# Reading the token rows of the scatter from GpSimd's queue instead of SyncE's, in a fused attention and expert kernel

## What was changed

The row loads of tiles 4 to 15 leave SyncE's order of instructions. GpSimd issues them itself: after the fourth scatter of tile t (k = 3), it waits until all six scatters of tile t - 1 have landed and then reads the rows of tile t + 3 into the buffer that they freed. A second set of semaphores, `r_late`, counts these loads. The loads of the first four tiles stay with SyncE.

```diff
+        r_late = [a.sem(f"d_r_late{i}") for i in range(XR)]
...
             def rows(t):
-
-                wait(sp, sent[t % XR], 16 * TOPK * (t // XR))
                 sp.dma_start(xr[:, t % XR], io.xd[NBX * BT + t * TT:NBX * BT + (t + 1) * TT, :])\
                     .then_inc(r_in[t % XR], 16)
...
             for u in range(NSH):
                 for e in experts_at(u):
                     weights(e)
-                if XR + u < NT:
-                    rows(XR + u)
...
             def scatter(t, k):
-                if k == 0:
-                    pool.wait_ge(r_in[t % XR], 16 * (t // XR) + 16)
+                if k == 0 and t < XR:
+                    pool.wait_ge(r_in[t], 16)
+                elif k == 0:
+                    pool.wait_ge(r_late[t % XR], 16 * (t // XR))
                 nc.gpsimd.indirect_dma_start(io.xd, bass.IndirectOffsetOnAxis(g.idx[:, t, k:k + 1], 0),
                                              xr[:, t % XR], None).then_inc(sent[t % XR], 16)
...
+            def rows(t):
+
+                pool.wait_ge(sent[t % XR], 16 * TOPK * (t // XR))
+                pool.dma_start(xr[:, t % XR], io.xd[NBX * BT + t * TT:NBX * BT + (t + 1) * TT, :])\
+                    .then_inc(r_late[t % XR], 16)
+
             for t, k in SENDS:
                 scatter(t, k)
+                if k == TOPK // 2 and XR <= t - 1 + XR < NT:
+                    rows(t - 1 + XR)
```

## What the kernel has to compute

```python
scores = jax.nn.sigmoid(x @ gate_w)
# two of four groups are masked out, then:
_, selected_experts = jax.lax.top_k(masked_scores, K)          # K = 6 of E = 32
weights = jnp.take_along_axis(original_scores, selected_experts, axis=-1)
weights = weights / jnp.sum(weights, axis=-1, keepdims=True)
xs = x_exp[sort_idx]                                            # token rows grouped by expert
g = jax.lax.ragged_dot(xs, w_gate, group_sizes)
u = jax.lax.ragged_dot(xs, w_up, group_sizes)
d = jax.lax.ragged_dot(jax.nn.silu(g) * u, w_down, group_sizes)
expert_out = jnp.sum(out * weights[..., None], axis=1)
shared = jax.nn.silu(x @ sw_gate) * (x @ sw_up) @ sw_down
return (expert_out + shared).reshape(B, S, H)
```

## Where the time went without the edit

| | us |
|---|---|
| median of 3 runs | 4458.01 |
| lowest, highest | 4454.43, 4459.38 |
| span of the profiled execution | 4505.4 |
| PE busy in the span | 3831.0 (85%) |
| DVE busy | 3457.5 (77%) |
| POOL busy | 2745.0 (61%) |
| ACT busy | 2418.6 (54%) |

### One profiled run, no edit

One profiled execution on the slowest core, in us unless ns is written; L12 is line 12 of the kernel. 1 busy time (PEld: TensorE's weight loads), 2 busy tenths in 40 slices (PEclk: granted clock), 3 DMA queues, 4 the chain that ended last, 5 costly groups with the idle time before them and its releaser, 6 DMA issues. The chain is left out here.

```text
span 4505.4 us, 102740 instructions
## 1 busy us (share of the span) xinstructions
PE 3831.0 (85%) x34578; PEld 2946.1 (65%) x34578; DVE 3457.5 (77%) x5405; ACT 2418.6 (54%) x4087; POOL 2745.0 (61%) x2148
## 2 busy tenths in 40 slices
PE   5659999999999999999997825892199999999945
PEld 3427777767777777777776813782167777777734
DVE  4658888878888887888885236645789999999957
ACT  4625555555555555555554014441168888888833
POOL 5667877767767776777871244345635555655532
PEclk8879999999999999999999957996599999999956
DMA  6257778868878787788774537764345545455410
GB/s 247 106 125 164 166 169 175 167 149 171 165 165 166 164 168 160 159 171 176 165 158 115 173 111 191 182 167 118 111 127 132 129 132 129 132 127 133 112 33 26
DMA packets 1236085, 657.20 MB, mean 146 GB/s; under 512 B 1087825, under 2 KB 1162449, under 8 KB 1230654
## 3 DMA queue, kind: packets, MB, share of 16 engines
q1 hardware_dynamic: 1218654, 606.60, 58.4%
q0 software_dynamic: 9216, 22.03, 1.7%
q10 hardware_dynamic: 7760, 22.55, 1.4%
HBM read 187.16 MB, written 142.34 MB: 73 GB/s over the span
## 5 line engine op out<-in xcount | busy, mean ns | idle before, releaser
L113 PE MATMUL a_pa<-a_pTh,a_ch 125*128 125x224 f16 x3072 | 798.3, 260 | 24.1 <-issue 12.4
L2024 POOL TENSOR_TENSOR b_pTl<-b_pe,b_pTh 125x1344 f16<-125x1344 f32 x192 | 539.8, 2812 | 427.6 <-ACT b_pTh L2083 393.5
L115 PE MATMUL a_pa<-a_pTh,a_cl 125*128 125x224 f16 x3072 | 797.6, 260 | 0.0
L114 PE MATMUL a_pa<-a_pTl,a_ch 125*128 125x224 f16 x3072 | 797.4, 260 | 0.0
L704 ACT ACTIVATE a_pr<-a_pr,a_nmax 112x1500 f32<-112x1500 f32 x256 | 395.1, 1543 | 561.5 <-DVE a_nmax L783 561.5
L832 POOL TENSOR_TENSOR a_ksq<-a_kb 125x512 f32<-125x512 f32 x384 | 434.4, 1131 | 282.3 <-DVE a_kb L765 207.4
L849 POOL TENSOR_TENSOR a_kb<-a_kb,a_rk 125x512 f32<-125x512 f32 x384 | 511.3, 1331 | 68.5 <-POOL a_kb L849 34.3
L783 DVE CUSTOM_DVE_ANT_0 a_pr<-a_ps,a_mask 112x1500 f32<-112x1500 f32 x256 | 439.6, 1717 | 128.7 <-PE a_ps L115 128.6
L797 DVE SCALAR_TENSOR_TENSOR a_pl<-a_pr,a_inv,a_ph 112x1500 f16<-112x1500 f32 x256 | 508.5, 1987 | 12.8 <-ACT a_ph L711 11.3
L2129 DVE TENSOR_REDUCE b_mx<-b_ps 112x3 f32<-112x1500 f32 x256 | 438.8, 1714 | 51.4 <-PE b_ps L2206 50.8
L2076 ACT ACTIVATE b_pe<-b_pt 125x448 f32<-125x448 f32 x768 | 393.3, 541 | 110.4 <-PE b_pt L2228 105.0
(11 more groups left out here) (377 smaller groups left out, 10823.2 us busy)
## 6 DMA issues: line engine op xcount, KB each, us to landing
b_ks<-b_kn SPq DMA_DIRECT2D x768, 93.8 KB
scratch_cT<-a_cT SPq DMA_DIRECT2D x64, 768.0 KB
b_cT<-scratch_cT SPq DMA_DIRECT2D x32, 1536.0 KB
a_ctx<-ctx SPq DMA_DIRECT2D x128, 360.0 KB
scratch_xd<-q_zero ACTq DMA_DIRECT2D x4, 4736.0 KB
scratch_yd<-e_y SPq DMA_DIRECT2D x74, 256.0 KB
scratch_oT<-a_ot SPq DMA_DIRECT2D x16, 896.0 KB, 4.5
m_oT<-scratch_oT SPq DMA_DIRECT2D x16, 896.0 KB
```

Of the source, the lines that this page charges most:

```text
L113: nc.tensor.matmul(out, a_hi, b_hi, start=start, stop=False)
L114: nc.tensor.matmul(out, a_hi, b_lo, start=False, stop=False)
L115: return nc.tensor.matmul(out, a_lo, b_hi, start=False, stop=stop)
L2024: nc.gpsimd.tensor_tensor(pTl[:, n % 2, :, 0:RP], pe_[:, n % NP], pTh[:, n % 2, :, 0:RP], ALU.subtract).then_inc(s["l_pool"], 1)
```

## A guess before measuring

GpSimd's scatters were taken to set the start of the expert tiles; 12 added transfers cost 15 us, the weights may hide some, so plus 12 us: 4470 us, range 4447 to 4484 us.

## On the chip

The edit hardly moved the run time (+0.23%).

| | before | after |
|---|---|---|
| median, us | 4455.81 (14 runs) | 4465.26 (14 runs) |
| lowest, highest | 4447.78, 4459.80 | 4457.60, 4472.58 |
| span of the profiled execution | 4505.4 | 4464.1 |

The ratio of after to before is 1.0023, with a 95% interval of 1.0015 to 1.0031. That is 10 us slower (7 to 14 us): 0.0023 x 4456 = 10.2. (The medians themselves differ by 9.5 us.) The profiled executions say the opposite, 41 us shorter. That contradiction has to be cleared up first, since the times decide.

The account below looks back on a forecast made before the run.

Parts of the forecast that it names:

- the stretch in which all engines but GpSimd crawled: Between 2652 and 2700 us of the profile before, DVE busy 8.29 of 48 us; claimed not to be in full in timed runs.
- the 39.3 us of waits for token rows: GpSimd's 6 waits for rows among the scatters in the profile before; claimed nearly absent from the timed runs.
- SyncE would then reach each row load early: Without the slow stretches SyncE issues row loads early enough, so the 39.3 us vanish in the kernel before already.
- the scatters, at about 120 us, set the start of the expert tiles: GpSimd's 96 scatters at 1.25 us each, 120 us, were to decide when the expert tiles start, near 2754 us.
- a plain load costs GpSimd 1.25 us as a scatter does: Estimate for the 12 transfers moved to GpSimd, by the scatter's price: 12 x 1.25 = 15 us added.
- the wait for the tile before would be short: GpSimd's waits for the previous tile's scatters come four scatters (5 us) after its last; claimed short, no size given.
- the weights would hide some of the loss: Weights arriving almost as late as the scatters may hide some of the 15 us, leaving plus 12 us.
- The strongest case against: Row waits real in timed runs: 39.3 less 15 us leaves 24 us, 4434 us with earlier weights; chance of faster 0.20.

## Review

### Why the prediction was right: the scatters set the start, and the profile's waits were not in the timed runs

The cause of the loss is that GpSimd's time up to the last scatter sets when the expert tiles may start, and the change puts 12 more instructions and some waits on GpSimd there. From the first to the last of 96 scatters it was 124.9 us in the kernel before and 136.9 us in the changed one. SyncE had all its weights issued and stood 31.4 us, waiting for the last scatter, and its first expert transpose started 2.8 us after the last scatter in both. The kernel took 4465.26 us instead of 4455.81. The spans of the two undisturbed traces, 4454.2 and 4464.1 us, differ by 9.9 us: the first scatter came 3.9 us earlier, the scatters took 12.0 us longer, the expert tiles (SyncE's first transpose to its last) 2.2 us longer, and what follows 0.4 us less. Two runs bear it out: 12 fills of 0.58 us on GpSimd, with no transfer in them and the loads left with SyncE, made it 4.6 us slower (1 to 9 us), and the 12 loads cut into 24 of the same bytes made it 17.9 us slower than before (13 to 25 us).

That GpSimd's added time costs kernel time is thus shown. How the loss of some 10 us divides is not. The loads' own time is 6.8 us in the trace. Moving the loads behind the sixth scatter of their tile took GpSimd's other waits, 4.9 us, out of the trace, and yet that kernel took 4467.81 us, 4 to 12 us over before.

Point by point, the prediction said:

- That the stretch in which all engines but GpSimd crawled, and with it the 39.3 us of waits for token rows, was not in the timed runs. Right. The kernel before, profiled again, had a span of 4454.2 us instead of 4505.4, and 0.6 us of such waits. No timed run of the kernel before took more than 4461.97 us. What gave it away in the page of the profile were the span, 47.4 us over the time, and a DMA share of only 0.50 while all engines but GpSimd were mostly idle.
- That SyncE would then reach each row load early. Right, and it had a consequence not thought of: SyncE waited 30.9 us, in ten waits, for scatters to free the buffers, with the weights behind it in the queue. The change does free the weights, and TensorE finished the shared tiles earlier and then idled 41.0 us instead of 22.2 us. Nothing is gained by it, as the scatters end last. With SyncE's twelve waits for scatters put back, and the loads still on GpSimd, the kernel took 4464.55 us; the changed kernel on that chip took 4470.65 us in five runs, but 4465.26 us in fourteen others, so whether the earlier weights even cost a few us is open. Their two traces don't show it, with spans of 4463.1 and 4462.3 us.
- That the scatters, at about 120 us, set the start of the expert tiles, near 2754 us. Right in kind and some 5 us short: 124.9 us, as a part of the scatters took up to 1.46 us instead of 0.94, and SyncE's first expert transpose came at 2758.61 us.
- That a plain load costs GpSimd 1.25 us as a scatter does, 15 us for twelve. Wrong, this term was sized too large: 0.57 us busy. The issue gap of 0.30 us stands ahead of the following scatter in either case, so it is paid once. Twelve loads add 6.8 us.
- That the wait for the tile before would be short, as its last scatter lies 5 us back. Wrong in size the other way: three of the twelve waits took 4.9 us together (2.6 us in a second trace of the changed kernel). There GpSimd could go on only 6.3 to 7.5 us after it had finished issuing the tile's last scatter, as in the first of the three:

```profile
2658.83 0.94 POOL L1409 DMA_INDIRECT scratch_xd<-d_xr,idx  x1 [0.30 <-issue]
...
2666.89 0.56 POOL L1435 DMA_DIRECT2D d_xr<-scratch_xd  x1 [1.66 <-DMA scratch_xd<-d_xr,idx]
```
- That the weights would hide some of the loss, 3 us of 15. Not so: SyncE stood waiting for the last scatter for 12.4 us even before the change, so nothing hides there.

The sum of 12 us came from one term twice too large, one wait left out and a discount that doesn't exist. The terms measured in the trace, 6.8 and 4.9 us, give 11.7 us. That the sum came near this, and near the 10 us of the times, is luck; the direction and the reason for it were not. The strongest case against, a kernel 24 us faster because the 39.3 us of waits for rows go and only 15 us of transfers come, would have needed those waits in the timed runs, and they were not there.

The Trainium skill, page "Perfetto Trace Analysis", section "DMA Instruction — SWDGE (GPSIMD)", says that the profiler's end for a transfer issued by GpSimd is when its descriptors are made, not when the data has moved. The trace of the changed kernel agrees as far as it can: its 12 row loads show 0.57 us each on GpSimd, and took 2.6 to 8.8 us from issue to landing.

```profile
L1435 POOL DMA_DIRECT2D d_xr<-scratch_xd x12: 561/568/609, 2639.8 to 2739.3; - x12
...
DMA to landing us min/median/max: 2.6/4.8/8.8
```

What made the engines crawl in that one execution is not settled. It was seen in one of eight traces, in the first of two of the kernel before, and no run set out to provoke it. The Trainium skill, page "NOTIFIC — the notification-queue block", section "Overflow: three behaviours, one of which stalls the engine", gives as one of three settings for a full queue of notification records that the engine writing them is stalled until software drains it; no run here shows that this was the cause.

### What to carry to other kernels

Before a wait in a profile is taken as a gain to be had, the profiled span is held against the timed runs: a stage in which nearly all engines idle together and a span about 1% too long are a reason to profile the same kernel again. Work that is moved off one queue should not land on the engine whose work ends last in that stage. Here that was GpSimd, of whose own time each plain load took 0.57 us, and the queue that was relieved already had 12.4 us to spare.

### What the runs showed of the hardware

- A plain load of 112 rows of 1 KB costs GpSimd 0.57 us, and one of 56 rows 0.56 us. It is less than an indirect scatter of 112 rows (0.94 us) and more than the same load costs SyncE's queue (a median of 0.31 us in the undisturbed trace of the kernel before, 0.43 us for the four that stay there in the changed one).
- An instruction put between two scatters adds about its busy time: the 0.30 us gap ahead of a scatter is there once, whatever stands before it (issue gaps of 28.6 us in total both without and with the 12 loads, and 27.0 us with 12 fills).
- In the disturbed execution SyncE's issues lasted 0.70 us and started 1.4 us apart, and TensorE's matmuls started 0.70 us apart or a multiple of it, while GpSimd's scatters kept their steps of 1.25 us. From 2694 to 2700 us, with no scatter being issued, the DMA share was 0.00 and the other engines still hadn't recovered.

```profile
2669.62 0.70 SPq L1348 DMA_DIRECT2D d_stg<-L_ffn_w_gate  x1
2671.02 0.70 SPq L1348 DMA_DIRECT2D d_stg<-L_ffn_w_up  x1
...
2697.66 0.37 PE L113 MATMUL e_pd<-wd,e_hh 128*128 128x256 f16 x1 [1.03 <-issue]
2698.36 0.37 PE L114 MATMUL e_pd<-wd,e_hh 128*128 128x256 f16 x1 [0.33 <-issue]
2699.06 0.37 PE L115 MATMUL e_pd<-wd,e_hl 128*128 128x256 f16 x1 [0.33 <-issue]
...
2694.00:2700.00 6.00, 2.10 (x7) 0.70 (x7) 0.00 (x0) 0.00 (x0) 0.00 (x0) 0.50 0.00 1
```
